# An attention and FFN block: a fourth more of the depthwise convolution on VectorE and ScalarE, and a cast moved from VectorE to ScalarE

### Which function is being tuned?

```python
def act_quant(x):                       # per row
    scale = 127.0 / jnp.clip(jnp.max(jnp.abs(x), axis=-1, keepdims=True), 1e-05)
    return jnp.clip(jnp.round(x * scale), -128, 127) / scale
def weight_quant(w):                    # ternary
    scale = 1.0 / jnp.clip(jnp.mean(jnp.abs(w)), 1e-05)
    return jnp.clip(jnp.round(w * scale), -1, 1) / scale
def bit_linear(x, w):
    return jnp.einsum('bsd,hd->bsh', act_quant(x), weight_quant(w))

x = x + layernorm(attention(layernorm(x)))        # 16 heads, window of 128
h = bit_linear(layernorm(x), w1)                  # 1024 -> 4096
h = depthwise_conv1d(h, conv_w, conv_b)           # 3 taps along the rows
h = jax.nn.silu(h)
x = x + layernorm(bit_linear(h, w2))              # 4096 -> 1024
```

### What was edited?

From slice 2 on the chunks whose number is a multiple of 4 stay on TensorE (8 of 32, before 12 of 32: those with 0, 3 or 6 modulo 8), and the other 24 are convolved by ScalarE and VectorE. In the same slices the casts of the rounded groups are issued on ScalarE, all eight after the last SiLU of the slice and ahead of the first evacuation of the next; VectorE keeps the scaling and rounding. The first two slices are as they were.

```diff
--- before.py
+++ after.py
@@ -851,7 +851,7 @@
         return pb[ofs][:, :] if sm == NS - 1 and i == 0 else pM[i * 2 + ofs][:, :]
 
     def on_pe(n):
-        return n < 2 * HCH or n % 8 in (0, 3, 6)
+        return n < 2 * HCH or n % 4 == 0
 
     pe_count = list(itertools.accumulate(int(on_pe(n)) for n in range(NCK)))
 
@@ -1313,6 +1313,12 @@
                 e.activation(out=w2r[:, k * D:(k + 1) * D], in_=t16f[k % 3][:, :], func=AF.Sign,
                              saturate=False).then_inc(s_sgnA, 1)
 
+            def quant_round(g):
+                e.wait_ge(s_hi, g + 1)
+                e.wait_ge(s_mm2, 2 * (g // 8 - 1))
+                e.copy(H2q[(g // 8) % 2][:, (g % 8) * 4 * TS:(g % 8 + 1) * 4 * TS],
+                       Hi[g % 3][:, :]).then_inc(s_h2q, 1)
+
             def ffn_act():
                 for s in range(NS):
                     for kind, h in act_order(s):
@@ -1329,6 +1335,10 @@
                     if s == 1:
                         for k in (25, 27, 29, 31):
                             sign(k)
+                            yield
+                    if s >= 2:
+                        for g in range(8 * s, 8 * s + 8):
+                            quant_round(g)
                             yield
 
             def last_half():
@@ -1516,8 +1526,6 @@
 
             def quant_round(g):
                 e.wait_ge(s_hi, g + 1)
-                if g >= 16:
-                    e.wait_ge(s_mm2, 2 * (g // 8 - 1))
                 e.tensor_copy(H2q[(g // 8) % 2][:, (g % 8) * 4 * TS:(g % 8 + 1) * 4 * TS],
                               Hi[g % 3][:, :]).then_inc(s_h2q, 1)
 
@@ -1611,12 +1619,13 @@
                 e.wait_ge(s_sxB, s + 1)
                 for g in range(8 * s, 8 * s + 8):
                     quant_scale(g)
-                    if g % 8 >= 1:
+                    if s < 2 and g % 8 >= 1:
                         quant_round(g - 1)
                     if s == 0 and g >= 4:
                         next(signs, None)
                         next(signs, None)
-                quant_round(8 * s + 7)
+                if s < 2:
+                    quant_round(8 * s + 7)
                 if s == 1:
                     for _ in signs:
                         pass
```

### What did one profiled run look like?

The page is one execution under the profiler, slowest core; times in us unless marked ns, Lnnn a source line. Parts: engine busy times, 40 slices in busy tenths (PEclk is TensorE's granted clock), DMA queues, the critical chain, the costliest instruction groups (busy, mean ns, idle before and its releaser), DMA issues.

```text
span 953.1 us, 20443 instructions; the slowest of 8 cores (941.1 to 953.1 us)
## 1 busy us (share of the span) xinstructions
PE 878.5 (92%) x6124; PEld 534.5 (56%) x6124; DVE 747.5 (78%) x1331; ACT 552.7 (58%) x1140; POOL 126.9 (13%) x147
## 2 busy tenths in 40 slices
PE   2798999999999897869799899999999999999996
PEld 1343455555555443327677376585775856748543
DVE  3875558888889268884789899797997979979883
ACT  1244497788778558777677167192580934908400
POOL 3321000000000367773000000000000000000000
PEclk9998999999999899979899999999999999999999
DMA  9986699989996248799957312021040210102002
GB/s 200 255 239 195 208 251 252 267 235 254 236 260 186 74 141 243 238 233 253 248 198 207 87 45 71 1 90 26 23 92 1 90 24 23 68 1 90 1 24 109
DMA packets 66169, 136.76 MB, mean 143 GB/s; under 512 B 23822, under 2 KB 34318, under 8 KB 66064
## 3 DMA queue, kind: packets, MB, share of 16 engines
q1 hardware_dynamic: 60096, 125.92, 45.3%
q0 software_dynamic: 5968, 9.55, 6.7%
HBM read 114.12 MB, written 25.17 MB: 146 GB/s over the span
## 4 chain that ended last, share of the span: by engine, by line
PE 49%; DVE 7%; issue 4%; DMA 2%; POOL 2%; ACT 2%; DVEq 0%; ACTq 0%; POOLq 0%
PE po L1199 21%; PE pb L1139 14%; PE po L1139 7%; PE po L1162 4%; DMA x3sp<-late 2%; DVE apar L1558 2%; PE po L1116 2%; PE pb L1199 1%; POOL late L962 1%; DVE st L1409 1%; DVE st L1410 1%; DVE st L1398 1%; ACT late L1246 1%; DVE st L1399 1%; DVE B2all L1541 0%
## 5 line engine op out<-in xcount | busy, mean ns | idle before, releaser
L1199 PE MATMUL po<-B2all,late 128*128 128x512 fp8e4 x960 | 212.5, 381 | 0.0
L1139 PE MATMUL pb<-x3w,w1r 128*128 128x258 bf16 x1368 | 178.1, 276 | 0.0
L1199 PEld LDWEIGHTS po<-B2all,late 128*128 128x128 bf16 x960 | 94.3, 98 | 110.9 <-issue 2.2
L1139 PEld LDWEIGHTS pb<-x3w,w1r 128*128 128x128 fp8e4 x1368 | 134.2, 98 | 22.8 <-issue 0.2
L495 ACT ACTIVATE Ex<-pS,negC 128x384 bf16<-128x384 f32 (+1 forms) x256 | 129.3, 567 | 30.1 <-PE pS L391 30.1
L1284 ACT CAST Ab<-pb 128x258 bf16<-128x258 f32 x171 | 63.6, 379 | 67.6 <-PE pb L1139 65.1
L1139 PE MATMUL po<-x3w,w1r 128*128 128x258 bf16 x680 | 90.3, 273 | 0.0
L1162 PE MATMUL po<-Ab,diag 128*128 128x256 bf16 x408 | 68.2, 276 | 18.1 <-ACT Ab L1284 10.6
L994 POOL TENSOR_TENSOR rsq<-vae,mhalf 128x1 f32<-128x1 f32 x16 | 9.4, 589 | 493.5 <-DVE vae L1484 480.8
L1139 PEld LDWEIGHTS po<-x3w,w1r 128*128 128x128 fp8e4 x680 | 66.2, 97 | 10.7
L1116 PE MATMUL po<-wvs,mid 128*128 128x512 bf16 x256 | 66.2, 405 | 3.8 <-ACT mid L1240 3.8
(11 more groups left out here) (173 smaller groups left out, 1469.3 us busy)
## 6 DMA issues: line engine op xcount, KB each, us to landing
wst<-w1t SPq DMA_DIRECT2D x38, 512.0 KB, 8.4
mid<-w2t SPq DMA_DIRECT2D x32, 512.0 KB, 5.6
xin<-w1t SPq DMA_DIRECT2D x26, 512.0 KB, 9.5
xin<-x SPq DMA_DIRECT2D x16, 512.0 KB, 8.1
xin<-w2t SPq DMA_DIRECT2D x16, 512.0 KB, 8.9
wst<-w2t SPq DMA_DIRECT2D x16, 512.0 KB, 8.9
mid<-x SPq DMA_DIRECT2D x16, 512.0 KB, 5.5
x2sp<-late SPq DMA_DIRECT2D x16, 512.0 KB, 7.6
```

The costliest lines, as they stand in the source:

```text
L1139: ins = e.matmul(pA[n % 3][:, 0:258], w1r[:, d * DH + h * 128:d * DH + (h + 1) * 128], x3w[s % 2][:, d * XP + 15:d * XP + 273], start=(d = ...
L1199: return e.matmul(pm(sm, i, ofs), H2q[sm % 2][:, h * TS + i * 128:h * TS + (i + 1) * 128], w2r[:, h * D + ofs * 512:h * D + (ofs + 1) * 51 ...
```

### How fast was the old version?

| | before |
|---|---|
| median of 3 runs | 954.82 us (953.51 to 955.64) |
| profiled execution: time, span of its slowest core | 954.74 us, 953.1 us |
| busy share of that span: TensorE matmul, VectorE, ScalarE | 92%, 78%, 58% |
| ScalarE (line 1287) waiting for VectorE (line 1527), from 640 us on | 66.8 us in 4 waits, longest 16.7 |
| ScalarE (line 1284) waiting for TensorE, longest wait | 9.4 us |
| ScalarE, 128x1024 int16 to bf16 (line 1276) | mean 1149 ns |
| VectorE, 128x1024 int16 to bf16 (line 1521), 700 to 830 us | mean 418 ns |
| VectorE, scale and round 128x1024 (line 1527), the same stretch | mean 1216 to 1220 ns |

### Faster or slower?

The kernel needs nearly the same time, 0.29% less.

The changed kernel takes 952.82 us (median of 20 runs) against 955.03 us (20 runs): the ratio is 0.9971, with a 95% interval of 0.9960 to 0.9981, or 1.8 to 3.8 us faster (955 x the two ends). All ratios leave out the slow runs: three of the 20 after, at 1024 to 1032 us, in which the cores of one die had a lower granted clock (0.86 to 0.90), and one before, at 1050 us. The forecast was 949.6 us, 5.1 us faster.

What follows compares the result with a forecast made beforehand. TensorE was taken to bound the kernel from the third slice on; 1.31 us saved a slice less 0.5 lost to ScalarE was written as 0.85, 5.1 in all, giving 949.6 us, range 947.0 to 953.2.

Steps and rivals of the forecast that it cites:

- What bounds the kernel: From the third slice on TensorE's gapless chain sets the pace; four convolutions fewer save at most 1.31 us a slice, 7.9 in all.
- Who takes part of it back: Among the chunks after the first eight, ScalarE needs 4.16 us for four against TensorE's 3.93, falling behind by 0.23.
- How much is hidden: Of ScalarE's lag of some 1.4 us by a slice's end, three accumulators hide about 0.9, so 0.5 is lost.
- The casts on ScalarE: At 1.15 us each in ScalarE's waiting time, they end about with the second product; first two evacuations come later, in time.
- VectorE: Per slice, eight convolution steps of 0.44 us more, eight casts of 0.42 less: about even; most of its 3.38 us wait stays.
- The sum: Over six slices, 1.31 us less 0.5 lost, written as 0.85 us a slice, 5.1 us faster in all.

### Why the forecast of 5.1 us was right in direction and too large

Some words first. For each slice of 256 rows TensorE runs through 32 chunks of 128 channels of the first product, with the convolutions that are left to it; this is the stretch. Then comes the second product of the slice before. ScalarE evacuates each chunk, that is, it copies it out of one of TensorE's three accumulators; for a chunk that VectorE convolves it also reads it a second time to write the middle of the three taps. Later it applies the activation, SiLU.

**What bounds the kernel: right.** From the third slice on TensorE's chain was gapless before, but for one wait of 0.45 us for ScalarE at the end of the last slice's chunks. Four convolutions of 0.33 us less per slice are 1.31 us, and that was the ceiling: when ScalarE's SiLUs were cut to 64 of 256 columns, the stretch went from 32.74 us (before) to 31.47, 1.27 less, with TensorE busy throughout.

**Who takes part of it back: right.** The forecast named ScalarE's pace among the chunks, four of them in 4.16 us against TensorE's 3.93. The changed kernel's trace shows 4.11, without a gap on ScalarE from the tenth chunk on, and in the second half of the stretch TensorE stalling once in every four chunks, 4.11 to 4.12 us apart. This is the main cause of the outcome: the stretch is 32.19 us in place of 31.4, 0.76 us of the 1.31 are gone in each slice, and 0.55 is what a slice gains. Moving only the convolutions gave a stretch of the same length, so the casts do not make it; cutting ScalarE's SiLUs, with VectorE's work unchanged, took all but 0.04 us of the stretch's loss away (ratio to before 0.9926, against 0.9971 for the changed kernel). The cut run also shows the price of a SiLU: from its start to the next start 0.33 us for 64 columns (750.23 to 750.56), 0.50 for 256 in the changed kernel (757.88 to 758.38). The Trainium skill ("ScalarE: Activation LUTs", section "What ACT_TABLE_LOAD costs") gives 0.833 ns a column, from which 192 columns are 0.16 us by estimate. The traces' 0.17 agrees.

**How much is hidden: wrong, and this is the step that made the forecast too large.** It put ScalarE's lag at 0.23 us per four chunks, 1.4 us by the end, and let the three accumulators hide 0.9 of that. Measured, the lag is 0.18 per four chunks (4.11 - 3.93), about 1.1 us over the six groups of four, and the first stall comes after two groups: only some 0.35 us is hidden, and four stalls of 0.18 follow. So 0.76 us a slice is lost where 0.5 was forecast (0.04 of it at the slice's first convolution). So little is hidden because a chunk's accumulator is not free when its copy is made, but only after the middle tap has been read from it too. The trace shows it: in each of the four stalls the weights of the waiting chunk load 0.11 to 0.12 us after that reading ends (756.77 to 756.88, for one; the copy had ended at 756.38). After the first of the six groups the room was already used up: the weights of chunk 14 load 0.11 us behind such a reading, at 748.65, just in time. That an earlier release of the accumulator would give the loss back was not tried.

**The casts on ScalarE: right in their length, but not free.** The forecast was that they end about when the second product does and that the next evacuations still come in time. Eight casts do fit into the time in which ScalarE had waited, and they ended 0.25 us behind the second product in a later slice. But in one slice, the one behind the first casts on ScalarE, they ended 0.60 us behind it; TensorE's first convolution waited 0.23 us for an evacuation that stands behind them, and that slice gained 0.19 us instead of 0.55. Moving the casts alone changed the time by a ratio of 1.0011 (0.9998 to 1.0025); its traces show 0.05 us lost in some slices and 0.4 in two of the six, about 1.0 us in all on each of the eight cores.

**VectorE: right but for the last slice.** Eight convolution steps more and eight casts less about cancel in busy time (747.5 to 749.5 us). By the distance from start to start the forecast's count was a little kind: the steps cost 8 x 0.40 = 3.2 us a slice, and without the casts the scaling of a slice takes 9.09 us in place of 11.78, 2.7 less. VectorE still waits 2.06 us for TensorE's transposes of the row maxima where it waited 3.38; only in the last slice the maxima came late (they ended at 901.70, and the transposes' weights loaded at 901.81), and 0.23 us was lost. Here the two halves of the change depend on each other: with the convolutions moved and the casts left on VectorE that room was used up, TensorE waited 0.27 to 0.32 us for the row maxima in most slices and 1.70 in the last, and the ratio was 0.9998 (0.9980 to 1.0015). From slice 2 on the traces show 0.4 us gained by the convolutions alone, 1.0 us lost by the casts alone, and 3.3 us gained by both. The casts gain nothing by themselves; they make room for the convolutions.

**The sum.** Slices gained 0.59, 0.19, 0.55, 0.56, 0.53 and 1.11 us, less 0.23 in the last scale: 3.3 us by the traces, 1.8 to 3.8 by the timed runs, against 5.1 forecast. The forecast's own terms, 1.31 - 0.5, make 0.81 us a slice and not the 0.85 that it wrote, so about 4.9 us in all. The whole difference between 5.1 and 3.3 is six times 0.85 - 0.55 = 0.30 us. That the rest leaves no trace is luck: the slice behind the first casts lost 0.36 us and the last scale 0.23, while the last slice gained 0.56 more than the others, which was not forecast. Before, its stretch ended in the convolution that waited 0.45 us for ScalarE, and now no convolution stands there.

### What carries over to other kernels?

When work moves off the bounding engine, lay out the pace of the next engine for the same unit of work and see how many units the buffers between them let it lag; the room counts from the last read of a buffer, not from the first (here 0.35 us was hidden where 0.9 was expected). An engine that is 64% busy over the span can still bound a stretch: ScalarE idled for more than 15 us in every slice and was the slowest among the chunks. A move that costs time by itself (1.0 us here) can be what lets another one pay, so time the halves apart and together before either is dropped.

### What did the runs show of the hardware that was not expected?

**A short wait of TensorE can be followed by a lower clock.** In the changed kernel with six SiLUs of each slice moved behind its chunks, all eight cores waited 1.92 to 1.95 us for the row maxima in the last slice, and on three of them the 14 matmuls behind the wait took 4.87 us instead of 3.19. The timeline of one such core:

```profile
899.95 0.30 PE L1170 MATMUL po<-sb_idenf,amx 128*128 128x128 f32 x1 [1.93 <-DVE amx L1593]
900.08 0.27 PE L1171 MATMUL po<-sb_idenf,amx 128*128 128x128 f32 x1
900.19 4.87 PE L1199 MATMUL po<-B2all,late 128*128 128x512 fp8e4 x14
```

The granted clock of these stretches (the number before the last two):

```profile
884.00:898.00 14.00, 14.00 (x68) 6.37 (x66) 13.45 (x17) 7.57 (x17) 0.00 (x0) 1.00 0.00 1
900.40:905.10 4.70, 4.70 (x15) 1.98 (x14) 3.20 (x11) 0.00 (x0) 0.23 (x1) 0.64 0.01 2
```

It fell from 1.00 (2.4 GHz) to a mean of 0.64, mostly the lower level of 1.2 GHz, after 1.93 us without a matmul, and the slice took 1.7 us longer than on the other five cores (62.12 to 62.15 us against 60.44 to 60.47). Waits of 1.64 to 1.70 us at the same place, on all eight cores with the convolutions moved alone, were followed by 14 matmuls in 3.18 to 3.19 us. The kernel before has such a wait too, of 2.65 to 2.68 us in slice 1, where the change does not act: the 14 matmuls behind it took 4.41 to 4.87 us on six cores (granted clock 0.65 on one of them, from 536.5 to 541.4 us) and 3.19 on two (1.00). So a wait of one length did both, and what decides between them is not shown.

**The recorded duration of a ScalarE instruction grows while it runs without a gap.** In the changed kernel a SiLU of the same shape is recorded with 0.62 us at the start of the gapless run (747.27) and 0.90 at its end (767.57), though the next one starts 0.49 to 0.50 us later at both ends. The starts of the copies are 4.06 us apart for four chunks and their ends 4.11, as far apart as TensorE's stalls: here the ends told the pace.
